# Starting cross-attention's first batches inside the past-state stage of a decoder kernel

### Which function is being tuned?

```python
q, k, v = heads(x @ Wq + bq), heads(x @ Wk + bk), heads(x @ Wv + bv)
output = merge(softmax(q k^T * SCALE) v) @ Wo + bo
rq, rk, rv = heads(output @ Wrq + brq), heads(past @ Wrk + brk), heads(past @ Wrv + brv)
recursive = merge(softmax(rq rk^T * SCALE) rv).mean(over the 2 pasts)
gate = sigmoid(concat([output, recursive]) @ Wg + bg)
x = layernorm(x + output * (1 - gate) + recursive * gate)
# cross-attention, per batch; one block, so twice the local attention
Q, K, V = heads(x @ Wq.T + bq), heads(ctx @ Wk.T + bk), heads(ctx @ Wv.T + bv)
x = layernorm(x + (2 * softmax(Q K^T * scale) V) @ Wo.T + bo)
# then a mixture of experts with its norm, and layer 1
```

### Which lines change?

Group 0 and group 1 of cross-attention (batches 0 to 7) get their key and query projections, splits and row spreads at fixed steps of pairs 2 to 7 of the past-state stage (the row spread of group 1's queries follows after the last pair, as it overwrites queries still in use). The layer norm after self-attention is taken for four batches at a time as pairs finish: statistics on VectorE, the power, the norm and the bias on GpSimd, where VectorE and ScalarE (with a square root) did this before. The maxima of cross batches 0 and 1, with their values' projections, go into steps 4 to 12 of the last pair. All of these use the bank `misc` through `claim`. Cross-attention's loop then begins at slot 2 instead of slot 0; the last pair's last products, context, transposes, gate and residual are put into its slots 2 to 4, on the projection bank. The core of the diff:

```diff
 def split_bank(c, name, g):
 
-    return c.score_banks[0] if g == 0 and name in ("self_k_", "cross_k_") else c.proj_bank
+    if name in ("cross_k_", "cross_q_") and g < 2:
+        return c.misc
+    return c.score_banks[0] if g == 0 and name == "self_k_" else c.proj_bank
+
+
+def turn_bank_x(c, g):
+
+    return c.misc if g < 2 else c.proj_bank
+
+
+def neg_out(c, ph, i):
+
+    return c.misc.bitcast(BF16)[0:NH, 0:P] if ph == "cross_" and i < 2 else c.neg_cols[0:NH, :]
...
+        if cross and i == 2:
+            pe.wait_ge(*s.after("rec_norm", 4 * NPAIR - 1))
+            pe.wait_ge(*s.after("cross_neg", 2))
...
+        elif cross:
+            pe.wait_ge(*s.after("rec_max", 2 * ALL_STEPS))
...
+        elif cross:
+            pe.wait_ge(*s.after("rec_exp", ALL_STEPS - 1))
...
-    if cross:
-        project_k(0, ("rec_exp", 16 * NPAIR))
-        turn_x(0)
-        project_q(0)
-        turn_x(1, ("cross_q_rest", 1))
...
+        if tail:
+            tail(t, 0)
+        if cross and t == 4:
+            turn_x(2, ("rec_y", NPAIR))
...
-    if cross:
-        high_of("k", 1, 0)
-        middle_act(c, act, "cross_k_", 0, c.qk_parts[:, 1], c.left[:, 1, :])
-        copy_x(0)
-        high_of("q", 0, 0)
-        middle_act(c, act, "cross_q_", 0, c.qk_parts[:, 0], c.left[:, 0, :])
-        copy_x(1)
...
-    if cross:
-        rest_of("k", 1, 0)
-        dve.wait_ge(*s.after("ln1_rstd", 1))
-        for i in range(4):
-            norm_x(i)
-        low_dve(c, dve, "cross_k_", 0, c.qk_parts[:, 1], c.left[:, 1, :])
-        rest_of("q", 0, 0)
-        for i in range(4, 8):
-            norm_x(i)
-        low_dve(c, dve, "cross_q_", 0, c.qk_parts[:, 0], c.left[:, 0, :])
...
+class CrossPool:
+
+    def __init__(self, c, pool):
+        self.c, self.pool, self.s = c, pool, c.sem
+
+    def split(self, which, g):
+        c = self.c
+        n = "qk".index(which)
+        middle_low_pool(c, self.pool, "cross_" + which + "_", g, c.qk_parts[:, n], c.left[:, n, :])
+
+    def statistics(self, g):
+        late_ln_pool(self.c, self.pool, "ln1_", g, g + 1)
+
+    def norm_x(self, i):
+        c, pool, s = self.c, self.pool, self.s
+        if i >= 8:
+            pool.wait_ge(*s.after("cross_x_turned", i // 4 - 1))
+            pool.wait_ge(*s.after("cross_keep", i - 7))
+        x, y = c.xn4[:, (i // 4) % 2, i % 4, :], column(c.Y[:, i:i + 1, :])
+        pool.tensor_scalar(x, y, c.mv[:, i, 0:1], c.rstd[:, i:i + 1], ALU.subtract, ALU.mult).then_inc(s["cross_x_norm"], 1)
+        pool.wait_ge(*s.after("cross_x_norm", i + 1))
+        pool.tensor_tensor(y, x, c.b_xo[:, :], ALU.add).then_inc(s["cross_keep"], 1)
+
+    def in_past(self, n, place):
+
+        if (n, place) in ((2, 0), (4, 0)):
+            self.split("k", n // 2 - 1)
+        if (n, place) in ((5, 0), (7, 0)):
+            self.split("q", n // 2 - 2)
+        if (n, place) in ((2, 2), (4, 2), (6, 2)):
+            self.statistics(n // 2 - 1)
+        for i in {(3, 0): (0, 1), (3, 1): (2, 3), (5, 0): (4,), (5, 1): (5, 6), (5, 2): (7,),
+                  (7, 0): (8,), (7, 1): (9, 10), (7, 2): (11,)}.get((n, place), ()):
+            self.norm_x(i)
+
+    def run(self):
+        self.statistics(3)
+        self.norm_x(12)
+        self.norm_x(13)
+        self.split("q", 2)
+        self.norm_x(14)
+        self.norm_x(15)
+        self.split("k", 2)
+        self.split("q", 3)
+        self.split("k", 3)
...
+    def in_past(n):
+
+        if n < 0:
+            sp.wait_ge(*s.after("self_v_proj", B))
+            sp.wait_ge(*s.after("self_k_proj", 4))
+            sp.wait_ge(*s.after("self_q_proj", 4))
+            for g in range(3):
+                load(g)
+        if n in (3, 5):
+            keys((n - 3) // 2)
+        if n in (6, NPAIR):
+            queries((n - 6) // 2)
...
+    def cross_head(self, x, n, k):
+
+        if (n, k) in ((2, 0), (4, 0)):
+            self.claim("cross_k_rest", n // 2)
+            x.project_k(n // 2 - 1)
+        if (n, k) in ((4, 8), (6, 8)):
+            self.claim("cross_x_t", n // 2 - 1)
+            x.turn_x(n // 2 - 2)
+        if (n, k) in ((5, 0), (7, 0)):
+            self.claim("cross_q_rest", n // 2 - 1)
+            x.project_q(n // 2 - 2)
+        if n < NPAIR - 1:
+            return
+        if k in (4, 8):
+            self.claim("cross_v", k // 4)
+            x.project_v(k // 4 - 1)
+        if k in (7, 8, 9, 10):
+            x.max_scores((k - 7) // 2, (k - 7) % 2)
+        if k in (11, 12):
+            self.claim("cross_neg", k - 10)
+            x.turn_max(k - 11)
+
+    def in_cross(self, t, place):
+        n = NPAIR - 1
+        if (t, place) == (2, 0):
+            self.values(n, STEPS - 1)
+            self.bank, self.misc_free = self.c.proj_bank, ("rec_exp", ALL_STEPS)
+            self.turn_ctx(n, 3)
+        if (t, place) == (2, 1):
+            self.turn_sum(n)
+        if (t, place) == (3, 0):
+            self.gate_product(n)
+        if (t, place) == (3, 1):
+            self.turn_out(n)
...
+                self.cross_head(x, n, k)
+        self.values(NPAIR - 1, STEPS - 2)
...
+def last_bank(c, n, g=3):
+
+    return c.proj_bank if (n, g) == (NPAIR - 1, 3) else c.misc
...
+    def cross_head(x, n, k):
+
+        if (n, k) in ((2, 0), (4, 0)):
+            x.high_of("k", 1, n // 2 - 1)
+        if (n, k) in ((4, 8), (6, 8)):
+            x.copy_x(n // 2 - 2)
+        if (n, k) in ((5, 0), (7, 0)):
+            x.high_of("q", 0, n // 2 - 2)
+        if n == NPAIR - 1 and k in (11, 12):
+            x.copy_neg(k - 11)
+            x.rows(k - 11)
+
+    def in_cross(t, place):
+        n = NPAIR - 1
+        if (t, place) == (2, 0):
+            copy_ctx(n, 3)
+        if (t, place) == (2, 1):
+            copy_sum(n)
+        if (t, place) == (3, 0):
+            tanh(n)
...
+    def aggregate(self, g):
+        c, dve, s = self.c, self.dve, self.s
+        dve.wait_ge(*s.after("rec_stats", 2 * g + 2))
+        for i in range(4 * g, 4 * g + 4):
+            last = self.nc.vector.bn_aggr(c.mv[:, i, :], column(c.ln_raw[:, i:i + 1, :]))
+        last.then_inc(s["ln1_aggr"], 1)
+
+    def cross_head(self, x, n, k):
+
+        if (n, k) in ((2, 1), (4, 1)):
+            x.rest_of("k", 1, n // 2 - 1)
+        if (n, k) in ((5, 1), (7, 1)):
+            x.rest_of("q", 0, n // 2 - 2)
+        if (n, k) in ((2, 15), (4, 15), (6, 15)):
+            self.aggregate(n // 2 - 1)
+        if n < NPAIR - 1:
+            return
+        if k in (5, 9):
+            x.add_v_bias(k // 4 - 1)
+        if k in (7, 8, 9, 10):
+            x.maximum((k - 7) // 2, (k - 7) % 2)
+
+    def in_cross(self, t):
+        n = NPAIR - 1
+        if t == 2:
+            self.dve.wait_ge(*self.s.after("rec_norm", 4 * n + 3))
+            self.normalise(n, 3)
+        if t == 4:
+            self.add_residual(n)
+            self.statistics(n)
+            self.aggregate(3)
...
+        x.in_past(n, 0)
...
+            x = attention_pe(c, pe, "cross_", moe.in_cross, tail=past.in_cross)
+            past.run(x)
+            for t in range(2, LAST + 1):
+                x.slot(t)
```

More of the change, by code:

```diff
@@ L13 @@
+from collections import namedtuple
 from contextlib import ExitStack
@@ L602, in attention_pe, with slot @@
         pe.wait_ge(*s.after("load_turn", c.n_load_turn * 16))
-    for t in range(LAST + (1 if cross else 0)):
+    def slot(t):
         if 0 <= t - 2 < B:
@@ L730, in attention_act, with slot @@
         spread_rows(c, act, "self_k_", 0, c.KT[:, 0], c.qk_parts[:, 1], K_ORDER, "self_kt0")
-    for t in range(LAST + 1):
+    def slot(t):
         if 0 <= t - 2 < B:
             exp(t - 2, 0)
-        if 0 <= t - 1 < B:
+        if tail:
+            tail(t, 0)
+        if cross and t == 4:
+            copy_x(2)
+        if 0 <= t - 1 < B and not (cross and t - 1 < 2):
             copy_neg(t - 1)
@@ L744, in attention_act, with attention_dve @@
             copy_ctx(t - 2)
+        if tail:
+            tail(t, 1)
         if more:
             more(t)
-def attention_dve(c, dve, ph, more=None, lead=None):
+    return SlotsACT(begin, slot, high_of, copy_x, copy_neg, rows)
+def attention_dve(c, dve, ph, more=None, lead=None, tail=None):
     nc, s = c.nc, c.sem
@@ L879, in attention_dve @@
             more(t)
+    return SlotsDVE(begin, slot, rest_of, maximum, add_v_bias)
 def attention_pool(c, pool, ph):
     s = c.sem
[L884 to L893, removed]
     for g in range(1, 4):
         middle_low_pool(c, pool, ph + "q_", g, c.qk_parts[:, 0], c.left[:, 0, :])
-        if cross and g < 3:
-            residual(4 * g + 4)
-            residual(4 * g + 5)
@@ L899, in attention_pool @@
         middle_low_pool(c, pool, ph + "k_", g, c.qk_parts[:, 1], c.left[:, 1, :])
[L900 to L903, removed]
+        if g == 2:
             middle_low_pool(c, pool, "past_", 0, c.rq_parts[:, 3], c.left[:, 2, :])
[L905 to L910, removed]
+    for g in range(4):
```

(62 more changed lines are left out.)

149 lines of the change are left out of this document (57 added, 92 removed).

### What did one profiled run look like?

The page is one execution under the profiler, slowest core; times in us unless marked ns, Lnnn a source line. Parts: engine busy times, 40 slices in busy tenths (PEclk is TensorE's granted clock), DMA queues, the critical chain, the costliest instruction groups (busy, mean ns, idle before and its releaser), DMA issues.

```text
span 654.6 us, 14380 instructions
## 1 busy us (share of the span) xinstructions
PE 542.8 (83%) x5354; PEld 299.2 (46%) x5354; DVE 467.5 (71%) x1059; ACT 347.9 (53%) x593; POOL 196.1 (30%) x321
## 2 busy tenths in 40 slices
PE   2588887799999999999945888787899896979785
PEld 0255454233333333333312555554344355879674
DVE  3466667589989989999234687783686646897786
ACT  2256656268778787787831565654010134427861
POOL 6122202240110111101121321333513347396442
PEclk8799999689999999999965699999899999999996
DMA  5449440010010001000103421305367520001001
GB/s 153 104 124 239 130 130 3 1 50 3 2 36 17 2 23 30 2 2 3 50 10 88 114 67 48 86 3 163 111 245 259 174 102 1 1 8 43 3 25 42
DMA packets 44545, 44.08 MB, mean 67 GB/s; under 512 B 6902, under 2 KB 35318, under 8 KB 44342
## 3 DMA queue, kind: packets, MB, share of 16 engines
q1 hardware_dynamic: 42460, 42.01, 22.3%
q10 hardware_dynamic: 2016, 1.15, 0.7%
HBM read 25.18 MB, written 1.18 MB: 40 GB/s over the span
## 4 chain that ended last, share of the span: by engine, by line
PE 50%; DVE 17%; ACT 11%; issue 8%; DMA 7%; POOL 4%; SPq 2%; ACTq 1%; DVEq 0%; POOLq 0%
PE banks L1060 9%; PE banks L1040 6%; ACT probs L650 5%; DVE rec_negmax L1217 5%; PE banks L424 4%; PE banks L505 4%; PE banks L996 4%; PE banks L1567 4%; DMA past_mem<-gates 3%; PE banks L1071 2%; PE banks L490 2%; DMA shared<-neg_T 1%; DVE left L374 1%; DVE negmax L788 1%; DMA shared<-qk_parts 1%
## 5 line engine op out<-in xcount | busy, mean ns | idle before, releaser
L1217 DVE TENSOR_REDUCE rec_negmax<-banks 128x2 bf16<-128x512 f32 x256 | 167.8, 688 | 22.1 <-PE banks L996 15.0
L1145 ACT ACTIVATE probs<-banks 128x1024 f32<-128x1024 f32 x128 | 131.1, 1025 | 43.6 <-PE banks L1040 42.7
L788 DVE TENSOR_REDUCE negmax<-banks 128x8 bf16<-128x1024 f32 x64 | 78.1, 1221 | 47.7 <-PE banks L467 47.7
L996 PE MATMUL banks<-shared 62*128 62x512 bf16 x256 | 97.5, 398 | 4.0 <-DVE rec_negmax L1217 4.0
L1040 PE MATMUL banks<-shared 64*128 64x256 bf16 x512 | 96.6, 279 | 3.2 <-DMA shared<-rec_neg_T 3.0
L1060 PE MATMUL banks<-probs,past_mem 128*32 128x256 f32 x1024 | 82.7, 395 | 1.6 <-ACT o_T L1152 1.0
L650 ACT ACTIVATE probs<-banks 128x1024 f32<-128x1024 f32 x64 | 65.5, 1024 | 27.9 <-PE banks L490 27.9
L1567 PE MATMUL banks<-shared,w_r 128*128 128x512 f32 x128 | 61.6, 618 | 7.1 <-DVE shared L1681 6.9
L1040 PEld LDWEIGHTS banks<-shared 64*128 64x128 bf16 x512 | 30.8, 94 | 71.3 <-issue 62.9
L1681 DVE TENSOR_TENSOR shared<-past_mem,out_T 128x512 f32<-128x512 f32 x64 | 42.7, 692 | 17.6 <-DMA past_mem<-gates 16.1
L505 PE MATMUL banks<-probs,shared 128*32 128x128 f32 x1024 | 42.1, 283 | 11.9 <-ACT probs L650 11.8
(11 more groups left out here) (258 smaller groups left out, 1006.7 us busy)
## 6 DMA issues: line engine op xcount, KB each, us to landing
past_mem<-gates SPq DMA_DIRECT2D x64, 256.0 KB, 4.8
shared<-qk_parts SPq DMA_DIRECT2D x90, 128.0 KB, 2.5
shared<-past_mem SPq DMA_DIRECT2D x30, 128.0 KB, 2.5
xk_T<-in_x_T SPq DMA_DIRECT2D x4, 256.0 KB, 3.5
w_r<-in_w_r SPq DMA_DIRECT2D x1, 1024.0 KB, 6.1
shared<-rec_neg_T SPq DMA_DIRECT2D x64, 2.0 KB
xk_T<-in_ctx_T SPq DMA_DIRECT2D x4, 256.0 KB, 3.3
past_mem<-in_ctx_T SPq DMA_DIRECT2D x8, 128.0 KB, 2.1
```

The source lines that it names most:

```text
L788: nc.vector.tensor_reduce(c.negmax[:, i % 2, :].rearrange("p (r j) -> p r j", r=2)[:, :, 4 * half:4 * half + 4], c.max_pair.rearrange("p ( ...
L996: self.nc.tensor.matmul(c.max_banks[r], c.QT[64 * r:64 * r + 62, g % 2, j, off:off + P], c.rKT[64 * r:64 * r + 62, j, :], start=True, stop ...
L1145: nc.scalar.activation(c.probs[:, i % 4, :], c.score_pairs[i % 2], ACT.Exp, scale=HEAD_SCALE)\
L1217: self.nc.vector.tensor_reduce(out, c.max_banks[r].rearrange("p (a t) -> p a t", a=NP_PAST), AX_X, ALU.max, negate=True).then_inc(s["rec_m ...
```

### What were the times without the change?

| what | value |
| --- | --- |
| time, median of 3 runs | 656.05 us (653.54 to 656.14) |
| the profiled execution's own time, its span | 656.42 us, 654.6 us |
| PE busy, share of the span | 542.8 us, 83% |
| DVE busy | 467.5 us, 71% |
| ACT busy | 347.9 us, 53% |
| POOL busy | 196.1 us, 30% |
| DMA moved | 44.08 MB |

### What happened to the run time?

Run time went down by 2.8%.

The changed kernel takes 636.34 us (median of 4 runs, 634.36 to 640.22) against 656.1 us; the ratio is 0.9715, 95% interval 0.9663 to 0.9766. Its profiled execution took 634.36 us, the fastest of the four, with a span of 632.6 us and a mean granted clock of 0.969; the other three had 0.945 to 0.951.

The account below looks back on a forecast made before the run. TensorE sets the pace where the change acts, with a serial handover after it. 656.0 - 36.2 (handover) + 7.3 (moved work) + 2.5 (stalls) + 5 (tail) - 2 (clock) = 632.6, say 632 us; range 623 to 645.

Parts of the forecast that it names:

- The handover would go, 36.2 us: Last past-state exponential to cross-attention's first scores for the softmax: nearly all 36.2 us leaves the path.
- It was a chain, not a slow clock: Handover: gate, norm, projections, splits, spreads and first maxima follow one another; the held clock gives back only about 2 us.
- The moved work would cost TensorE 7.3 us, and 2.5 us of stalls: TensorE takes over projections, transposes, halves of maxima and small products, 7.3 us at full clock; waiting for VectorE's maxima, 2.5 us.
- four residual operations: Operations of 0.75 us each joining VectorE, whose maxima TensorE waits for; 2.5 us of stalls taken.
- 3.7 us of slack: VectorE's slack in sixteen steps, as the prediction put it, where the four residual operations join.
- the prices of the forecast: TensorE costs: projections at 0.86 us, groups of transposes at 0.63, halves of maxima at about 0.42.
- The dealt-out tail would cost 5 us, and a held clock give 2 back: First cross slots: last pair's transposes and gate about 3 us, waits for ScalarE's copies about 2; clock returns about 2.
- Later stages would move up unchanged: Stages after the changed stretch should start earlier, otherwise unchanged.
- The other side: Shared PSUM bank and in-order queues stall TensorE at some 18 pieces, 2 us each; ends near 660 us; slower 0.03.

### Why was the prediction right?

The cause of the gain is that the serial handover between the two attention stages went away: from the last past-state exponential to the first of cross-attention it took 36.8 us before and 0.9 us after. Of these 35.9 us the past-state stage takes back 10.7 and cross-attention 3.0; with 0.1 us from the stretches before and after, the span falls by 22.0 us, from 654.6 to 632.6 us, and the median time by 19.8, to 636.3 us. The forecast was 632 us, a fall of 24.

- **The handover would go, 36.2 us.** Right: 35.9 us.
- **It was a chain, not a slow clock.** It was granted 0.50 (1.2 GHz) for most of it, so a clock that no longer falls could have been the gain. With products of no use holding the clock at 1.00 in the kernel before, the handover still took 32.2 us, and the time fell by a ratio of 0.993 only. At most 4.3 us of these products stood on the chain themselves, so the clock was worth between 4.6 and 8.9 us of the 36.8. The Trainium skill describes such a fall (TensorE: Matmul & The Clock Gate, section HAM oscillation): waits for data bring the array back to half rate, and the work that follows starts slow. The traces agree: in the kernel before, the clock was 0.50 from 340 to 352 us, where TensorE was busy for 4.53 of 12 us and waited for VectorE, ScalarE and the row spreads.
- **Which part brought what.** The norm alone shortened the stretch from the first past-state to the last cross exponential by 2.9 us; norm, projections, splits and spreads together by 14.7; dealing out the last pair brought 7.1 more; moving the first two batches' maxima as well only 0.3. These are differences of single profiles; by two more profiles of the changed kernel the last figure is about 1 and 2.6. That last move takes two loop slots (one slot is one batch) off the path, and loses most of that to the last pair and to slot 4.
- **The moved work would cost TensorE 7.3 us, and 2.5 us of stalls.** The sum of 9.8 us was near (10.7 us measured), partly by luck, as its place was not right. The stalls were to come from four residual operations on a nearly full VectorE, whose 3.7 us of slack the prediction put down to sixteen steps; the 45 us of that window hold about 29 steps, since sixteen take 25.2 us. Even so pairs 0 to 6 became only 4.9 us longer, for three projections and two groups of transposes that cost 3.8 us at the prices of the forecast. It was the last pair that paid: 5.9 us, of which 4.0 are added products and 2.0 are waits, though VectorE had few maxima left. TensorE waited for the shared bank while the value bias stood behind a maximum on VectorE, and for ScalarE, which issued a DMA of 0.52 us between two exponentials, twice. With the bias a step earlier and these DMAs on SyncE, the last pair went from 29.1 to 26.6 us. The two edits were not run apart.
- **The dealt-out tail would cost 5 us, and a held clock give 2 back.** The net 3 us is what was measured (84.6 to 87.6 us), but by luck. Slots 2 and 3, which take in most of the tail, took 11.2 us together against 11.5 before, and what follows slot 4 became 1.6 us shorter; the 3 us come from slot 4, and there the clock did not stay up. In slot 4 TensorE waited 1.65 us for a residual that stood behind a maximum in VectorE's queue, and its clock fell to 0.54 just after; the slot took 10.3 us where the same slot took 5.4 before. With the residual put ahead of the maximum it took 5.8, cross-attention 83.2, and the kernel 631.0 us. In three profiles of the changed kernel the clock fell once each between the last pair and slot 4, twice in slot 4 and once at the end of the last pair; in four profiles with the residual first, two of them with the last pair's waits shortened too, it did not fall there. What brings it down in one execution and not in the next stays open.
- **Later stages would move up unchanged.** Right: from the last cross exponential to the end it took 205.3 us before and 204.5 after.
- **The other side** (every piece inserted stalls by 2 us) did not come about: some 18 pieces brought 13.7 us, waits and work together, 10.7 in the past-state stage and 3.0 in cross-attention.

The 4 us between 632 and 636.3 are not one step. The stretch that the change touches became 22.1 us shorter in the profile instead of 24, and the profiled execution ran at a mean clock of 0.969, the other three at 0.945 to 0.951; where these lost their clock was not recorded.

### What carries over to other kernels?

When two dense stages are joined by a chain of small dependent operations, count the chain from the last piece of the one to the first of the other, and move the links to where the busiest engine is already at work: a 36.8 us chain cost 10.7 us there and 3.0 us in the stage behind it. Then look at the first place in each queue where a moved piece stands behind an unrelated one; two reorderings of that kind (a residual ahead of a maximum; a bias one step earlier, together with two small DMAs on another queue) took the stretch from 298.8 to 292.3 us with no work removed. Undo each part alone before crediting it: the part that removed two whole slots was worth 0.3 to 2.6 us as it stood and 4.6 to 4.9 us after a reorder elsewhere.

### What did the runs show of the hardware?

The clock fell behind short waits, and not each time. In one profile of the changed kernel it was 0.54 from 356 to 362 us, behind 4 us in which TensorE was busy for 1.99 and waited for at most 1.65 at a time. In a second profile the same wait was there and the clock stayed at 1.00 through the slot; there it had fallen before, to 0.67 on average from 334 to 341 us, and a group of eight products that takes 0.64 us in the other profiles took 1.08 right behind a wait of 0.50. The same waits left the clock at 1.00 in four other profiles. The same kernel took 10.3, 7.5 and 8.5 us for the same slot in three profiles.

Useless fp32 products in the waits held the clock at 1.00 over 36 us, and the chain around them took 32.2 us instead of 36.8, although up to 4.3 us of these products stood on the chain themselves.

GpSimd's power, norm and bias for four batches of 128x128 in the past-state stage doubled its busy time there (12.64 us in 45 us for 5.79) and left VectorE and TensorE as they were: VectorE's maxima took 688 ns each in both kernels, and TensorE was busy for 43.92 us in place of 44.09.
